# Two-layer recurrent block: where seven row maxima, the last keys and the first values stand in the chunk stage

**Profiler page.** How to read it: one execution, slowest core, us unless ns; L and a number is a source line. 1 busy time by engine, 2 the same in 40 slices (tenths; PEclk the granted TensorE clock), 3 DMA queues, 4 the chain that set the end, 5 groups by cost and what they waited for, 6 DMA issues and landing times.

```text
span 658.8 us, 12559 instructions
## 1 busy us (share of the span) xinstructions
PE 605.7 (92%) x4496; PEld 405.9 (62%) x4497; DVE 484.2 (73%) x1140; ACT 353.1 (54%) x714; POOL 355.5 (54%) x369
## 2 busy tenths in 40 slices
PE   4878799989989899887999999999999998999996
PEld 2555699857664566554555555555555553688885
DVE  5765245448966586789777787979797884788986
ACT  2634455445863555442776666777676666433221
POOL 6627200077545415533788887888787868514211
PEclk9999999989997899996999999999999999999999
DMA  9801012210000000000000000000000000000101
GB/s 291 334 13 53 18 48 64 64 49 18 0 1 2 1 2 2 3 2 1 0 1 1 1 0 1 1 1 0 1 1 1 1 0 1 1 1 0 33 1 33
DMA packets 16616, 17.33 MB, mean 26 GB/s; under 512 B 1712, under 2 KB 15024, under 8 KB 16176
## 3 DMA queue, kind: packets, MB, share of 16 engines
q1 hardware_dynamic: 15536, 14.49, 6.6%
q0 software_dynamic: 1024, 2.10, 1.0%
HBM read 11.34 MB, written 5.24 MB: 25 GB/s over the span
## 4 chain that ended last, share of the span: by engine, by line
PE 76%; DVE 13%; ACT 5%; issue 3%; DMA 1%; POOL 1%; SPq 0%; DVEq 0%; ACTq 0%
PE ps L2033 13%; PE ps L2023 10%; PE ps L2013 8%; PE ps L1757 5%; PE ps L2161 5%; PE ps L1740 4%; DVE region L1078 3%; PE ps L1844 3%; PE ps L2151 2%; PE ps L2153 2%; PE ps L2152 2%; PE ps L1834 2%; PE ps L1926 2%; ACT region L1377 1%; PE ps L1749 1%
## 5 line engine op out<-in xcount | busy, mean ns | idle before, releaser
L1078 DVE TENSOR_REDUCE region<-ps 128x1 f32<-128x512 f32 x256 | 160.7, 682 | 38.6 <-PE ps L2013 38.1
L1530 ACT ACTIVATE region<-ps 128x512 f32<-128x512 f32 x256 | 138.1, 600 | 58.9 <-PE ps L2023 58.9
L761 POOL TENSOR_TENSOR region<-region 128x512 f32<-128x512 f32 x80 | 108.9, 1364 | 41.4 <-ACT region L1530 37.8
L2023 PE MATMUL ps<-qmr,kr 98*128 98x512 f32 x256 | 112.0, 441 | 2.6 <-ACT region L1530 1.8
L2013 PE MATMUL ps<-kr,qmr 96*128 96x512 f32 x256 | 102.9, 413 | 2.0 <-DVE region L1078 1.7
L2033 PE MATMUL ps<-region 128*32 128x512 f32 x512 | 93.2, 608 | 0.0
L2040 PE MATMUL ps<-region,ones 128*32 128x512 f32 x192 | 92.9, 606 | 0.0
L766 POOL TENSOR_TENSOR region<-region 128x512 f32<-128x512 f32 x64 | 82.0, 1281 | 11.8 <-ACT region L1530 8.0
L2023 PEld LDWEIGHTS ps<-qmr,kr 98*128 98x128 f32 x256 | 48.9, 192 | 54.3 <-issue 27.6
L2013 PEld LDWEIGHTS ps<-kr,qmr 96*128 96x128 f32 x256 | 49.5, 195 | 14.9 <-DVE region L1078 8.2
L1634 ACT ACTIVATE region<-ps 128x512 f32<-128x512 f32 x36 | 21.5, 598 | 56.8 <-PE ps L2153 56.8
(11 more groups left out here) (283 smaller groups left out, 1208.7 us busy)
## 6 DMA issues: line engine op xcount, KB each, us to landing
region<-in_w SPq DMA_DIRECT2D x2, 2048.0 KB, 12.9
slots_in<-zeros SPq DMA_DIRECT2D x1, 1536.0 KB, 9.2
region<-slots_in SPq DMA_DIRECT2D x6, 256.0 KB, 2.9
slots_out<-og SPq DMA_DIRECT2D x6, 256.0 KB, 2.4
e<-in_e SPq DMA_DIRECT2D x1, 1152.0 KB, 15.6
x<-in_x SPq DMA_DIRECT2D x4, 256.0 KB, 3.5
out<-y SPq DMA_DIRECT2D x3, 256.0 KB, 2.3
e<-in_e SPq DMA_DIRECT2D x1, 576.0 KB, 17.4
```

The costliest lines, as they stand in the source:

```text
L761: ins = pool.tensor_tensor(o, held(tiles[0]), held(tiles[1]), ALU.add)
L1078: dve.tensor_reduce(mxp[:, u // HM, u % HM:u % HM + 1], bank(b), AX.X, ALU.max).then_inc(mx_read, 1)
L1530: act.activation(pm[:, t // 2, t % 2 * HM * P:(t % 2 + 1) * HM * P], bank(SCORE_BANKS[n % 3]), ACT.Exp, scale=SCM).then_inc(p_whole, 1)
L2023: pe.matmul(bank(SCORE_BANKS[n % 3]), kr[0:M_ROWS, t * P:(t + 1) * P], qr[0:M_ROWS, parity, :], start=True, stop=True).then_inc(st_filled, 1)
```

**Starting point.**

| what | value |
|---|---|
| median of 3 runs | 661.49 us (661.45 to 662.37) |
| the profiled execution | 660.93 us, its span 658.8 us |
| TensorE matmul busy | 605.7 us (92%) |
| VectorE busy | 484.2 us (73%) |
| ScalarE busy | 353.1 us (54%) |
| GpSimd busy | 355.5 us (54%) |
| mean of one product for a row maximum (L2013, TensorE) | 413 ns |
| mean of one row maximum (L1078, VectorE) | 682 ns |

**Reference program.**

```python
# chunk attention: 16 heads of 8, chunks of 64 rows
attn = jnp.einsum('bhcqd,bhckd->bhcqk', q, k) * SCALE
attn = softmax(where(mask, -65000.0, attn))
out_local = jnp.einsum('bhcqk,bhckd->bhcqd', attn, v)
cross = sigmoid(jnp.einsum('bhcsd,bhcd->bhcs', q, cum_k) * SCALE)
out = out_local + cross[..., None] * cum_v[:, :, :, None, :] * 0.5

# attention with shared keys: 4 heads of 32, all rows see all rows
Q = (nx @ Wq.T).reshape(B, S, H, dk).transpose(0, 2, 1, 3)
Kc = nx @ Wkc.T
Vc = nx @ Wvc.T
attn = softmax(jnp.einsum('bhsd,btd->bhst', Q, Kc) * scale)
out = jnp.einsum('bhst,btd->bhsd', attn, Vc)
```

**Patch.** Seven of the sixteen maxima, 0 to 6, use bank 1 alone; the other nine use banks 4 to 7, but for number 11, which has bank 1. Maxima 0 and 1 stand in step 12, 2 in step 13, 3 in step 14, 4 to 6 in step 15, with 7 and 8 behind them; 9 to 11 and 12 to 15 stand in the two steps behind. The two query tiles move from step 12 to step 10, the first turned queries from step 13 to step 11, the last keys (`kaT` 3) from step 12 to step 13. The first values (`v1` 0) move from the attention stage of layer 0 to behind the first chunk scores. The array `mxp` gets a place of its own. Fills of bank 1 now also wait for the maxima that were put in front of them, and a maximum waits for the fill in front of it.

```diff
-FIRST_BANKS = (1, 4, 5, 6, 7)
-FIRST_MAXIMA = (range(0, 5), range(5, 9), range(9, 16))
+FIRST_BANKS = (1, 1, 1, 1, 1, 1, 1, 4, 5, 6, 7, 1, 4, 5, 6, 7)
+FIRST_MAXIMA = (range(6, 9), range(9, 12), range(12, 16))
...
-        mxp = region.take(HM, MU // HM)
+        mxp = sb("mxp", [P, HM, MU // HM])
...
-                 EARLY + 6: [("v1", 0), ("gate", 3), ("xn1", 1), ("xn1", 2)]}
+                 EARLY + 6: [("gate", 3), ("xn1", 1), ("xn1", 2)]}
...
-                  10: [("v1", 3), ("qkv", 7)], 11: [("kaT", 2), ("cross", 0), ("product", 2), ("split", 3)],
-                  12: [("kaT", 3), ("cross", 1), ("product", 3), ("weighted", 0), ("query_tile", 0), ("query_tile", 1)],
-                  13: [("cross", 2), ("query", 0), ("weighted", 1), ("added1", 0)],
-                  14: [("cross", 3), ("query", 1), ("weighted", 2), ("added1", 1)], 15: [("weighted", 3), ("added1", 2)]}
+                  10: [("v1", 3), ("qkv", 7), ("query_tile", 0), ("query_tile", 1)],
+                  11: [("kaT", 2), ("cross", 0), ("product", 2), ("split", 3), ("query", 0)],
+                  12: [("cross", 1), ("max0", 0), ("product", 3), ("weighted", 0), ("max0", 1)],
+                  13: [("kaT", 3), ("cross", 2), ("weighted", 1), ("added1", 0), ("max0", 2)],
+                  14: [("query", 1), ("cross", 3), ("weighted", 2), ("added1", 1), ("max0", 3)],
+                  15: [("max0", 4), ("max0", 5), ("weighted", 3), ("added1", 2)]}
...
             if i < NT:
                 chunk_order.append(("chunk_max", i))
+            if i == 0:
+                chunk_order.append(("v1", 0))
...
-        fills = [("turn1", 0), ("q1", 0), ("v1", 0)] + [b for b in chunk_order if b[0] in drains]
+        fills = [("turn1", 0), ("q1", 0)] + [b for b in chunk_order if b[0] in drains]
...
             def fill(stage, g):
                 pe.wait_ge(f_drained, drained_before[stage, g])
+                if maxima_before.get((stage, g)):
+                    pe.wait_ge(mx_read, maxima_before[stage, g])
...
-                if first and u >= 5:
-                    pe.wait_ge(mx_read, u - 4)
+                if first:
+                    users = [w for w in range(u) if FIRST_BANKS[w] == FIRST_BANKS[u]]
+                    if users:
+                        pe.wait_ge(mx_read, users[-1] + 1)
...
-                if u == 0:
-                    pe.wait_ge(f_drained, drained_by[fills[-1]])
-                elif u == 1:
+                pe.wait_ge(f_drained, filled_before[u])
+                if u == FIRST_BANKS.index(4):
                     pe.wait_ge(s_read, NT - 1)
-                elif u == 3:
+                elif u == FIRST_BANKS.index(6):
                     pe.wait_ge(s_read, NT)
```

More of the change, by code:

```diff
@@ L495, in bass_recurrent_two_layers @@
             drained_by[b] = drained_before[b] + drains[b[0]]
+        filled_before, maxima_before = {}, {}
+        for n, b in enumerate(chunk_order):
+            if b[0] == "max0":
+                filled_before[b[1]] = drained_by[[a for a in chunk_order[:n] if a[0] in drains][-1]]
+            elif b[0] in drains:
+                maxima_before[b] = sum(a[0] == "max0" for a in chunk_order[:n])
         tokens = lambda g: slice(512 * g, 512 * (g + 1))
@@ L1076, in maximum @@
                 dve.wait_ge(mx_filled, i * MU + u + 1)
-                b = FIRST_BANKS[u % 5] if i == 0 else MAX_BANKS[(i * MU + u) % 3]
+                b = FIRST_BANKS[u] if i == 0 else MAX_BANKS[(i * MU + u) % 3]
                 dve.tensor_reduce(mxp[:, u // HM, u % HM:u % HM + 1], bank(b), AX.X, ALU.max).then_inc(mx_read, 1)
@@ L2012, in maximum @@
                     pe.wait_ge(n_ready, NT // 2)
-                pe.matmul(bank(FIRST_BANKS[u % 5] if first else MAX_BANKS[(i * MU + u) % 3]), qm[0:R_ROWS, parity, h * P:(h + 1) * P], kr[0:R_ROWS, c:c + 512],
+                pe.matmul(bank(FIRST_BANKS[u] if first else MAX_BANKS[(i * MU + u) % 3]), qm[0:R_ROWS, parity, h * P:(h + 1) * P], kr[0:R_ROWS, c:c + 512],
                           start=True, stop=True).then_inc(mx_filled, 1)
```

**Estimate beforehand.** TensorE was taken to pace the chunk steps and VectorE their end; 661.5 us plus 1.4 for steps and end, plus 1.0 at the start, minus 0.9 from the clock gave 663.0 us, between 658.0 and 666.0.

**Outcome.** About level: a run takes 0.47% more time than it did.

The kernel with the change took 664.48 us (median of 25 runs, 662.21 to 668.12); the kernel before took 662.07 us in its 26 runs beside it (659.62 to 664.56). The ratio is 1.0047, with a 95% interval of 1.0031 to 1.0063: slower by 0.5%, or 3.1 us. The medians lie 2.4 us apart and the means 3.1 us (664.75 against 661.64 us).

The account below looks back on a forecast made before the run.

Parts of the forecast that it names:

- I count plus 1 us, as part of the delayed work falls after the clock's return: Start of chunk stage: values' projection goes behind first scores, next fill waits about 2 us later at clock 0.50; plus 1 us.
- The delay of the last chunk output but one: Chunk steps: six moved maxima sharing bank 1 and two earlier query tiles delay the last chunk output by 3.7 us.
- a gain of 1.55 us: Chunk steps: moving the last keys removes a wait of 1.55 us, already counted in the 3.7 us delay.
- a cost of its own for the query tiles: Chunk steps: two query tiles earlier on a full TensorE, counted within the 3.7 us delay, no separate size.
- The end of the stage: VectorE's last maxima block: six maxima fewer take off 3.6 us, gaps cost 1.3 us, so the end gains 2.3 us.
- Steps and end together: Chunk steps and their end: output delay of 3.7 us against an end 2.3 us shorter, plus 1.4 us.
- minus 0.9 us from the clock: End of the maxima block: with shorter TensorE idle time the clock may fall less; likeliest minus 0.9 us.

**Why the prediction was right or wrong.**

The kernel with the change was slower by 0.5%, and slower was forecast: 663.0 us against the measured 664.5 us, which lies in the stated range. In the sum behind it, one term was far too small, one somewhat too large, and one had the wrong sign in the profile. That the sum came near is in part luck: it gave plus 1.5 us, the measured loss is twice that, and an error of 2.1 us in one term was made up in part by one of 0.9 us the other way.

**The main cause is the first values' projection behind the first chunk scores.** Its return to its old place ahead of the scores, with nothing else changed, brought the changed kernel from a ratio of 1.0047 to 1.0014 (0.9988 to 1.0039) over the kernel before, and its lowest time from 662.21 to 659.24 us. Moved alone in the kernel before, it raised the lowest time from 659.07 to 662.11 us. No run of the three kernels with the projection moved took less than 662.1 us, and each of the three with it in its old place reached 659.4 us or less. The traces are clearer than the times: 11 steps on, the three with it moved were 2.9 to 3.1 us later than the kernel before, the other two level with it to 0.04 us. They also show the mechanism. The projection had filled part of TensorE's idle time ahead of the scores; the scores began no sooner without it, as they wait for VectorE's last output of the stage ahead. Behind the scores it took 1.75 us on TensorE and not 1.15, as the clock fell while it ran. The next fill of the bank waited 0.86 us more for VectorE to copy the values; VectorE had been idle for 0.49 us and could begin only when the projection had ended. What stays open is the size in the whole: moved alone, it gave a ratio of only 1.0018 (0.9999 to 1.0038), less than the 2.9 us that the trace of that run shows up to step 11.

**The term that was too small: "I count plus 1 us, as part of the delayed work falls after the clock's return".** Where the delay comes from was right, and about 2 us of it were named, but half was to be given back. Nothing was: step 11 came 3.1 us later. The clock's return moved back by more than the delay. Counted from the first chunk scores, the full clock was back after 12.1 us in the kernel before and after 15.8 us in the changed one; the time at 0.50 had grown from 10.2 to 13.7 us. The other profiles bear this out: with the projection moved it was 13.7 and 17.1 us, with it in its old place 10.2 us twice. All but the one with 17.1 us have a second such stretch, of 3.4 us, before 225 us. Both together make 17.1 us in every profile with the projection moved and 13.7 us in every other. The delay was counted as if the slow stretch ended at a fixed time. Why it grew is not shown.

**The delay of the last chunk output but one, forecast as 3.7 us, was 2.7 us.** With the values put back, that output stood 98.96 us behind the first chunk scores, against 96.31 us before. That is a sum of two parts: the six maxima on bank 1, each of which waits there for the reader before it, cost 3.65 us, and moving keys and queries, which the forecast counted as a gain of 1.55 us and a cost of its own for the query tiles, gained 1.0 us net.

**The end of the stage, forecast as 2.3 us shorter with 1.3 us of gaps between the maxima, was right at full clock.** With the values put back, it was 2.14 us shorter, with gaps of 0.74 and 0.51 us. Steps and end together were forecast at plus 1.4 us and measured at plus 0.5 us to the turn in that kernel. The early maxima thus bring nothing: with them also put back to the end, the kernel took 661.30 us against 662.26 us with them early. What is taken off VectorE's last block stands in front of a chunk maximum and behind waits for bank 1 instead.

**The term "minus 0.9 us from the clock" had the wrong sign in the profiled execution.** TensorE's pause ahead of the turn that opens the next stage did shrink, from 3.09 to 2.49 us, but the clock fell there all the same. And the pause ahead of the last outputs grew from 1.48 to 2.32 us, since only three maxima are multiplied there, where there were five; within it the clock fell to 0.50 in the profile of the change, and the stretch to the turn took 10.23 us and not 8.1. With the values put back, it did not fall there and held until the turn, which took 0.65 us and not 1.09: that is 0.44 of the 0.9 us. With TensorE given extra products in the pause ahead of the last outputs, the clock stayed up too and the stretch took 8.08 us; the median of the whole fell by 1.1 us, to 663.39 us, with intervals that overlap, and the lowest time did not fall (662.47 against 662.21 us). How often the fall comes is open: the kernel with the values put back had the same pause in its profile and no fall. Between whole runs of one kernel the time at the lower clock does differ: those of the change took 662.2 to 663.4 us at a mean clock of 0.974, and 666.8 to 668.1 us at 0.966 or 0.967. The Trainium skill, "TensorE: Matmul & The Clock Gate", Part 1, calls the number of products that the same kernel makes at the lower clock at its start "run-variable". The mean clocks of the runs agree with that, though none of them shows where in the kernel the difference lies.

For the profiled executions the terms add up: up to the turn that opens the next stage the changed kernel was 5.75 us later, counted from the first chunk scores. Of these 3.1 us are the values, minus 1.0 us keys and queries, 1.5 us the early maxima at full clock and 2.15 us the fall of the clock. The first scores began 0.85 us earlier, and behind the turn the changed kernel took 1.5 us more (359.0 against 357.5 us), which makes the 6.4 us between the spans. By the other profiles the last 1.5 us are not the change's: behind the turn the six profiles took 359.0 to 359.1 us where the clock was at 0.50 for 6.8 us between 553 and 569 us (the change, the values moved alone, the values and maxima put back), 357.5 us where it was so for 3.4 us (the kernel before), and 356.2 to 356.3 us where it was not (the values put back, the extra products). Most runs of the change had a higher mean clock than the profiled one, 0.969 to 0.974; that they lost less for want of the fall ahead of the last outputs is likely and not shown. Without it the terms give 0.5 us to the turn with the values put back, 3.1 us for the values and minus 0.4 us at the turn, 3.2 us in all, which fits the 3.1 us of the ratio.

**What to carry to other kernels.**

Work that stands in an engine's idle time costs nothing there; before moving it, look at what ends that idle time. If it is something else than this work, the move only puts its time, and its readers' time, on the path behind. Work taken off a last block pays only if its new place is free on every engine that handles it, the buffer included. Here six maxima through one shared bank cost 3.65 us on the way and saved 2.14 us at the end. When two single profiles are compared, count distances from a common landmark: here 5.75 us of the 6.4 us between the spans lay in the chunk stage, and the parts ahead of it and behind it differed by 0.85 us one way and 1.5 us the other.

**What the runs showed of the hardware.**

The time at the lower clock did not stay put when work at its start grew: with 2.6 us more to do there, it lasted 13.7 us (two profiles) or 17.1 us (one) and not 10.2 us (three), and nothing of the delay was made up. And in a pause of 2.32 us of TensorE the clock fell in one profile, 1.3 us after the pause began, and stayed at 1.00 in another of nearly the same kernel. Single times of one kernel spread over 3.5 to 8.4 us and went with the mean granted clock: ten runs of the change at 0.974 took 662.2 to 663.4 us, eight at 0.966 took 666.8 to 668.1 us. The lowest times of the six kernels fell into two narrow groups, 659.1 to 659.4 us and 662.1 to 662.5 us. They were not all reached at the same mean clock (0.971 with the values moved alone, 0.976 with them put back, 0.973 or 0.974 in the others), so they are a guide and no proof.
